# Five routed tiles among the routing steps of the last two batches, and a tile list in three parts

## The diff under test

The list is made in three parts by `schedule(r)`: three tiles once five batches are counted, two more once six are, from full tiles only (a count of at least 256 rows), and the other 18 at the end. The expert steps run on into tile 0; what came after them (`expert_tail` and the two final `ranks`) is spread over tiles 0 to 3 by a function `routing(t, u)` on each engine. The low parts of weight quarters 2 and 3 of tiles 0 to 4 are made by GpSimd (before: of tile 0 only). Tokens are turned through bank 7 and not 6, buffers of the routed tiles lie in columns of batches that are done, and in the expert steps the router logits and the turn of the mix come one unit later on TensorE, behind `gate_experts`.

```diff
+LIVE = 5
+EARLY = (3, 2)
 # sync engine
-            sp.wait_ge(experts_done, 1)
-            load_routed(0)
-            load_biases(0)
-            sp.wait_ge(tiles_done, 1)
-            sp.wait_ge(sent, 16 * ROUTED * BATCHES)
-            for t in range(1, TILES):
-                load_biases(t)
-                load_tokens(sp, t)
-                load_routed(t)
+            def load_round(r, tiles, batches):
+                for t in tiles:
+                    if t == tiles[0]:
+                        sp.wait_ge(owners_listed, r + 1)
+                    load_biases(t)
+                    if t == tiles[0]:
+                        load_routed(t, (0, 1))
+                        sp.wait_ge(rows_listed, r + 1)
+                        sp.wait_ge(sent, 16 * ROUTED * batches)
+                        load_tokens(sp, t)
+                        load_routed(t, (2, 3))
+                    else:
+                        load_tokens(sp, t)
+                        load_routed(t)
+            load_round(0, range(0, EARLY[0]), LIVE)
+            load_round(1, range(EARLY[0], sum(EARLY)), LIVE + 1)
+            load_round(2, range(sum(EARLY), TILES), BATCHES)
 # ScalarE, called after each unit of a routed tile
+            def routing(t, u):
+                if (t, u) == (0, 3):
+                    rows_out(BATCHES - 2, 2)
+                if (t, u) == (1, 1):
+                    gate_exps(BATCHES - 1)
+                    tops_exps(BATCHES - 2)
+                if (t, u) == (1, 2):
+                    gated(BATCHES - 1)
+                if (t, u) == (2, 2):
+                    tops_exps(BATCHES - 1)
+                if (t, u) == (3, 0):
+                    rows_out(BATCHES - 1, 2)
 # VectorE
+                    if U == 0 and s == LIVE + 2:
+                        schedule(0)
...
+            def schedule(r):
+                last, at, first = r == len(EARLY), sum(EARLY[0:r]), r == 0
+                n = TILES - at if last else EARLY[r]
+                over = (ALU.is_gt, C_TILE_ROWS) if last else (ALU.is_ge, C_TILE_ROWS + 1)
+                dve.wait_ge(count_ready, LIVE + r if not last else BATCHES)
...
+                dve.tensor_copy(te_sb[:, at:at + n], r_te[:, 0:n]).then_inc(owners_listed, 1)
...
+                dve.tensor_copy(te_sb[:, TE + at:TE + at + n], r_base[:, 0:n]).then_inc(rows_listed, 1)
...
+            def routing(t, u):
+                if (t, u) == (0, 0):
+                    schedule(1)
+                if (t, u) == (0, 1):
+                    experts_sum(BATCHES - 1)
+                if (t, u) == (0, 3):
+                    gate_hidden(BATCHES - 1)
+                    take_logits(BATCHES - 2)
+                    likeliest(BATCHES - 2, False)
+                if (t, u) == (1, 0):
+                    gate_logits(BATCHES - 1)
+                if (t, u) == (1, 1):
+                    gate_softmax(BATCHES - 1)
+                if (t, u) == (1, 2):
+                    for n in range(SHARED):
+                        mix_in(BATCHES - 1, n, False)
+                if (t, u) == (1, 3):
+                    slots(BATCHES - 2, False)
+                if (t, u) == (2, 1):
+                    take_logits(BATCHES - 1)
+                    likeliest(BATCHES - 1, False)
+                if (t, u) == (3, 0):
+                    slots(BATCHES - 1, False)
+                    schedule(2)
 # GpSimd
+            split_set(W_MO, 0)
+            send(BATCHES - 3)
+            split_set(W_MO + 1, 1)
             pool.wait_ge(x1_out, 32)
             for t in range(TILES):
+                if t == 2:
+                    send(BATCHES - 1)
                 add_results(t)
+                if t + 2 < sum(EARLY):
+                    split_set(W_MO + t + 2, t % 2)
+                if t == 0:
+                    send(BATCHES - 2)
 # TensorE
+            def routing(t, u):
+                if (t, u) == (0, 2):
+                    pe.wait_ge(totals_taken, 2)
+                    gate_experts(BATCHES - 1, True)
+                    mix_logits(BATCHES - 2, False)
+                    mix_rows(BATCHES - 2, False, 2)
+                if (t, u) == (1, 0):
+                    pe.wait_ge(logits_taken, BATCHES - 1)
+                    gate_second(BATCHES - 1)
+                if (t, u) == (1, 2):
+                    pe.wait_ge(gate_logits_done, BATCHES)
+                    ranks(BATCHES - 2, False)
+                if (t, u) == (2, 0):
+                    mix_logits(BATCHES - 1, False)
+                if (t, u) == (2, 2):
+                    mix_rows(BATCHES - 1, False, 4)
+                if (t, u) == (2, 3):
+                    ranks(BATCHES - 1, True)
```

More of the change, by code:

```diff
@@ L222, in program, with done_cols @@
         x1_tok = big[:, 3 * n_reg:4 * n_reg].rearrange("p (t d) -> p t d", d=D)
[L224 to L232, removed]
+        def done_cols(s, c, at, n):
+            assert at + n <= LIVE * SEQ
+            return big[:, s * n_reg + c * TOKENS + at:s * n_reg + c * TOKENS + at + n]
+        xt = [done_cols(i // 4, i // 2 % 2, i % 2 * SUBS * ROW, SUBS * ROW).rearrange("p (u r) -> p u r", u=SUBS)
+              for i in range(XT)]
+        yt = [done_cols(2, 0, i * SUBS * D, SUBS * D).rearrange("p (u d) -> p u d", u=SUBS) for i in range(2)]
+        b2r = [done_cols(3, i // 4, i % 4 * D, D) for i in range(XT)]
+        b1r = done_cols(2, 1, 0, XT * FC).rearrange("p (s f) -> p s f", f=FC)
+        xt_hi, xt_lo = ([a[:, :, i * TILE:(i + 1) * TILE] for i in range(2)] for a in (act_hi, act_lo))
+        U_PS, GL_PS, LG_PS, RANK_PS, U0_PS, TOTAL_PS = (bank[6][:, a:b] for a, b in (
+            (0, 2), (4, 8), (16, 32), (32, 48), (64, 80), (96, 104)))
         take = pieces(small, 0)
@@ L248, in program @@
         r_tiles, r_end, r_begin, r_te, r_base, r_cmp = take(E8), take(E8), take(E8), take(TE), take(TE), take(E8, 8)
-        take = pieces(big, 2 * n_reg)
-        r_past, r_own, r_from = (take(TE, E8) for _ in range(3))
+        r_start, r_more = take(E8), take(E8)
+        r_past, r_own, r_from = (done_cols(2, 1, XT * FC + i * TE * E8, TE * E8).rearrange("p (t e) -> p t e", e=E8)
+                                 for i in range(3))
         block = ctx.enter_context(nc.Block())
@@ L267, in load_tokens, with turn_unit @@
             row = queue.value_load(te_sb[0:1, bass.ds(t + TE, 1)], min_val=0, max_val=SLOTS - TILE)
-            queue.dma_start(xt[:, t % XT, :, :], routed_x[bass.ds(row, TILE), :].rearrange("(u p) r -> p u r", p=P))\
+            queue.dma_start(xt[t % XT][:, :, :], routed_x[bass.ds(row, TILE), :].rearrange("(u p) r -> p u r", p=P))\
                  .then_inc(xt_in[t % XT], 16)
+        def turn_unit(t):
+            return 2 if t in (sum(EARLY) - 1, sum(EARLY)) else 1
         def wait_added(queue, t):
@@ L459, in rows_out, with expert_step @@
                     act.activation(rows[:, :, n, 0:D], bank[7].rearrange("p (t d) -> p t d", d=D), ACT.Copy).then_inc(rows_done, 1)
-            def expert_step(s, experts, gates, routes, last=False):
+            def expert_step(s, experts, gates, routes):
                 for U in range(2 * UNITS):
@@ L474, in expert_step @@
                                            scale=type_w[:, bass.ds(s, 1), 0:1].rearrange("p a b -> p (a b)")).then_inc(ex_first_done, 1)
-                        if not (last and k == 1):
-                            split_hi(W_EX + 2 * s + k + 1, 1 - k, u)
-                    if U == 3 and routes:
+                        split_hi(W_EX + 2 * s + k + 1, 1 - k, u)
+                    if U == 4 and routes:
                         tops_exps(s - 2)
-                    if U == 4 and routes:
                         rows_out(s - 2, routes)
@@ L487, in _ @@
             expert_step(2, True, True, 1)
-            with act.Fori(3, BATCHES - 1) as s:
+            with act.Fori(3, BATCHES) as s:
                 expert_step(s, True, True, 2)
[L490 to L503, removed]
             def tokens_hi(t, slot):
                 act.wait_ge(tokens_ready, t + 1)
-                act.activation(xt_hi[:, slot, :, :], bank[6].rearrange("p (c n) -> p c n", c=DC), ACT.Copy).then_inc(tokens_hi_done, 1)
+                act.activation(xt_hi[slot][:, :, :], bank[7].rearrange("p (c n) -> p c n", c=DC), ACT.Copy).then_inc(tokens_hi_done, 1)
+            def routing(t, u):
[10 more added lines that the diff above has]
+                    rows_out(BATCHES - 1, 2)
             def routed_step(t):
@@ L521, in routed_step @@
                     if t < TILES - 1:
-                        if u == 1:
+                        if u == turn_unit(t + 1):
                             tokens_hi(t + 1, 1 - slot)
                         split_hi(W_MO + t + 1, 1 - slot, u)
+                    routing(t, u)
             tokens_hi(0, 0)
-            for q in range(2, QUARTERS):
-                split_hi(W_MO, 0, q)
             for t in range(TILES):
@@ L772, in likeliest, with slots @@
                 dve.wait_ge(picked_done, b + 1)
```

(130 more changed lines are left out.)

53 lines of the change are left out of this document (18 added, 35 removed).

## The computation

```python
# layer 1: per batch two of four experts, three shared experts, a gate from token 0
expert_out = out_a * wa + out_b * wb
g = softmax(relu(concat([expert_out[:, 0], s0[:, 0], s1[:, 0], s2[:, 0]]) @ gate_w1) @ gate_w2)
m = expert_out*g[:,0] + s0*g[:,1] + s1*g[:,2] + s2*g[:,3]
# then every token goes to the best 2 of 8 routed experts
probs = softmax(m @ Wr.T); top_v, top_i = top_k(probs, 2); top_v /= sum(top_v)
for e in range(8):
    w_e = sum(where(top_i == e, top_v, 0))
    out += (gelu(m @ W1[e].T + b1[e]) @ W2[e].T + b2[e]) * w_e
x = x + out
```

## Where the time went without the edit

| | before |
|---|---|
| median of 3 runs | 1005.88 us (1005.18 to 1006.0) |
| profiled execution: its own time, its span | 1006.27 us, 1004.6 us |
| TensorE busy | 909.0 us (90%) |
| VectorE, ScalarE, GpSimd busy | 579.3, 500.9, 272.8 us |
| mean granted TensorE clock | 0.963 |
| DMA | 135.96 MB, mean 135 GB/s |

### One profiled run, no edit

How to read it: one execution, slowest core, us unless ns; L and a number is a source line. 1 busy time by engine, 2 the same in 40 slices (tenths; PEclk the granted TensorE clock), 3 DMA queues, 4 the chain that set the end, 5 groups by cost and what they waited for, 6 DMA issues and landing times.

```text
span 1004.6 us, 15992 instructions
## 1 busy us (share of the span) xinstructions
PE 909.0 (90%) x5950; PEld 828.4 (82%) x5950; DVE 579.3 (58%) x977; ACT 500.9 (50%) x879; POOL 272.8 (27%) x152
## 2 busy tenths in 40 slices
PE   0379999999999999999999999995499999999995
PEld 0368677788888888889999999994499999999995
DVE  2578433342223233323479888886388778788882
ACT  2352422232233223223455555541498888888882
POOL 1364030010001001001334555553313333333333
PEclk9996999999999999999999999997699999999998
DMA  7122977030004102001554555521788888888862
GB/s 217 65 75 87 253 238 201 1 105 0 0 1 144 55 0 62 23 0 46 163 165 137 182 169 170 178 69 43 233 246 232 228 235 237 235 235 241 230 181 32
DMA packets 56045, 135.96 MB, mean 135 GB/s; under 512 B 9491, under 2 KB 26515, under 8 KB 55988
## 3 DMA queue, kind: packets, MB, share of 16 engines
q1 hardware_dynamic: 42242, 105.69, 34.5%
q0 software_dynamic: 12800, 28.50, 11.9%
q10 hardware_dynamic: 946, 1.03, 0.4%
HBM read 105.40 MB, written 29.79 MB: 135 GB/s over the span
## 4 chain that ended last, share of the span: by engine, by line
PE 77%; DVE 13%; DMA 3%; ACT 2%; issue 2%; POOL 1%; SPq 1%; POOLq 0%; ACTq 0%; DVEq 0%
PE bank L1010 24%; PE bank L1012 23%; PE bank L1011 23%; DVE big L738 2%; DVE w_lo L547 2%; DVE h_lo L553 2%; DVE mix L738 2%; DMA cvec<-in_cond_v 2%; PE bank L1075 1%; PE bank L1329 1%; DVE w_lo L564 1%; DMA routed_x<-rows,small 1%; PE bank L1065 1%; ACT w_hi L348 1%; PE bank L1249 1%
## 5 line engine op out<-in xcount | busy, mean ns | idle before, releaser
L553 DVE SCALAR_TENSOR_TENSOR h_lo<-bank,h_hi 128x512 fp32r<-128x512 f32 x192 | 131.9, 689 | 253.9 <-ACT h_hi L353 253.6
L353 ACT ACTIVATE h_hi<-bank 128x512 fp32r<-128x512 f32 x192 | 114.3, 597 | 328.1 <-PE bank L1012 266.9
L1010 PE MATMUL bank<-act_hi,w_hi 128*128 (+2 forms) x528 | 181.2, 343 | 38.1 <-DVE w_lo L564 37.9
L939 POOL TENSOR_TENSOR w_lo<-raw,w_hi 128x1024 fp32r<-128x1024 f32 x42 | 104.5, 2498 | 406.9 <-ACT w_hi L348 406.8
L1010 PE MATMUL bank<-h_hi,w_hi 128*128 128x256 f32 (+1 forms) x528 | 184.9, 350 | 6.1 <-DVE h_lo L569 3.6
L348 ACT ACTIVATE w_hi<-raw 128x1024 fp32r<-128x1024 f32 x172 | 183.6, 1070 | 0.0
L547 DVE TENSOR_TENSOR w_lo<-raw,w_hi 128x1024 fp32r<-128x1024 f32 x130 | 159.9, 1231 | 37.1 <-ACT w_hi L348 35.6
L1012 PE MATMUL bank<-act_hi,w_lo 128*128 (+2 forms) x528 | 178.5, 338 | 0.0
L1011 PE MATMUL bank<-act_lo,w_hi 128*128 (+2 forms) x528 | 178.4, 338 | 0.0
L1011 PE MATMUL bank<-h_lo,w_hi 128*128 128x256 f32 (+1 forms) x528 | 177.7, 337 | 0.0
L1012 PE MATMUL bank<-h_hi,w_lo 128*128 128x256 f32 (+1 forms) x528 | 177.6, 336 | 0.0
(11 more groups left out here) (175 smaller groups left out, 1487.7 us busy)
## 6 DMA issues: line engine op xcount, KB each, us to landing
raw<-in_w_moe SPq DMA_DIRECT2D x92, 512.0 KB, 4.7
raw<-in_w_ex SPq DMA_DIRECT2D x64, 512.0 KB, 3.9
routed_x<-pad_rows POOLq DMA_DIRECT2D x2, 8385.0 KB, 39.9
raw<-in_w_sh SPq DMA_DIRECT2D x12, 512.0 KB, 4.5
big<-routed_x SPq DMA_DIRECT2D x22, 258.0 KB, 4.3
big<-in_moe_b SPq DMA_DIRECT2D x23, 128.0 KB, 4.7
big<-in_xT SPq DMA_DIRECT2D x4, 512.0 KB, 14.4
raw<-in_w_l SPq DMA_DIRECT2D x4, 512.0 KB, 15.5
```

What stands on the lines that cost most here:

```text
L353: act.activation(h_hi[:, u % RING, :], bank[u % RING][:, :], ACT.Relu).then_inc(hi, 1)
L553: dve.scalar_tensor_tensor(h_lo[:, u % RING, :], bank[u % RING][:, :], 0.0, h_hi[:, u % RING, :].bitcast(F32), ALU.max, ALU.subtract).then ...
L939: pool.tensor_tensor(w_lo[:, slot, c], raw[:, q, :], w_hi[:, slot, c].bitcast(F32), ALU.subtract)\
L1010: pe.matmul(out, a_hi, b_hi, start=start, stop=False, skip_group_check=True)
```

## Forecast, written ahead of the run

TensorE was taken to set the pace on both sides, except in the gap between expert and routed matmuls. 1005.9 - 31 for the gap + 9 for stalls (4 list, 3 in-order waits, 2 ScalarE) = 984 us; 8 in 10 between 975 and 995.

## On the chip

New time over old: 1.0152, so slower.

The changed kernel takes 1021.22 us (median of 4 runs, 1019.71 to 1021.73) against 1005.7 us, 1.0152 times as long (95% interval 1.0139 to 1.0165). The forecast was 984 us.

What follows compares the result with a forecast made beforehand.

Steps and rivals of the forecast that it cites:

- The gap is worth 31 us: Between last expert and first routed matmuls: 26.5 us idle plus 3.2 and 1.2 us of low clock, the most to gain.
- Tokens and weights of tiles 0 to 4 are there in time: Tiles filling the gap: tokens, weights and list need six batches at most, so should be ready when the last expert step ends.
- 4 us of stalls for the list made three times: VectorE, early tiles: list work stands ahead of h_lo, which TensorE needs every 3 us; about 4 us added.
- 3 us for the in-order waits of expert sum, gate and mix: TensorE inside tiles 0 to 4: taking these waits in order adds about 3 us.
- 2 us for ScalarE's table loads and copies: ScalarE, five tiles: Exp table loads and row copies ask about 9 us against 7 us free; 2 us added.
- The clock: TensorE: low clock counted only as 3.2 and 1.2 us within the old gap's 31; no added term in the sum.
- the way to the other side: A dozen routing waits each stall TensorE 3 us and the clock falls: 36 us replace 31, 1011 us; slower: chance 0.03.

## Afterwards

### Why the forecast of 984 us was wrong

**What the main cause is.** The change did fill the gap of about 31 us between the expert steps and the routed tiles, but TensorE waits as long as before, in five pieces: 28.9 us idle from 640 to 800 us where it was 27.5. The waits are for VectorE, late for two reasons of like size: GpSimd's ten splits (subtractions that make low parts of weights) for tiles 0 to 4, eight of them new, stretch its operations (with them cut to 8 of their 1024 columns the kernel took 1004.4 us for 1021.2), and the arithmetic of the list stands ahead of what TensorE needs (without it 1007.3 us). With both taken away it took 991.6 us, 0.9866 of before. What makes the change slower and not merely useless is the clock: each wait is followed by work at the lower of the two levels, 1.2 GHz, and the work of that stretch loses 16.7 us to it where it lost 4.6.

**Which steps failed.** The forecast took 31 us off for the gap and put 9 us on for stalls inside the tiles: 4 for the list, 3 for TensorE's in-order waits, 2 for ScalarE. It put nothing on for the clock. The 4 us for the list and the 3 us for the in-order waits were too small: TensorE's waits for the expert sums, the ranks, the low parts of the tokens and h_lo came to 8.9, 7.5, 6.8 and 4.6 us, 27.8 us in all. And the clock, put at nothing, cost 16.7 us.

**The gap is worth 31 us, which leaves 975 us: borne out.** Idle time and the loss to the clock from 640 to 800 us come to 32.1 us before and 45.6 us after. Taken off the measured times, they leave 973.6 and 975.6 us, and 973.8 us for the kernel with both causes taken away. No kernel without such waits was run, so the floor itself stays an estimate from these numbers.

**Tokens and weights of tiles 0 to 4 are there in time: right at this pace.** No wait of the changed kernel from 640 to 800 us is for a DMA, and the wait of 15.5 us is gone. With both causes taken away one of 3.6 us appears, for a token load behind the stores of the last rows.

**4 us of stalls for the list made three times: too small.** The blocks on VectorE were 3.3, 3.7 and 4.4 us long, as the rows of before suggested. But 4 us is only about what three blocks of 4.3 us are longer than TensorE's unit of 3 us, as if TensorE had a whole unit of slack. It had not: the expert sum, which it takes in order, came behind the block and behind a weight split, and the waits for the sums and for h_lo in tile 3 came to 8.9 and 4.6 us. Taking the arithmetic out gave 13.9 us. With most of it moved behind the sums the kernel was 6.6 us faster, and part of the stall came back at the next waits: that for the tokens rose from 6.8 to 12.1 us.

**3 us for the in-order waits of expert sum, gate and mix: too small, and the overlap with GpSimd missing.** The forecast does not count what GpSimd's work does to VectorE's. The diff moves splits to GpSimd into just these stretches, and the trace of before shows in its own expert steps what that does: there a mix sum of 0.75 us takes 2.78 us while a GpSimd split runs. In the early tiles the mix took 5.85 us and a split of 1.23 us took 4.22. Operations whose first input lies in PSUM kept their length: all 192 h_lo of the shared and expert stages took 0.674 to 0.693 us, at least 16 of them while a GpSimd split ran. The Trainium skill states such a rule ("SBUF — State Buffer", section "Who interferes with whom"): a VectorE instruction with two SBUF inputs contends with a GpSimd instruction that reads SBUF, one with at most one SBUF input outside certain modes does not, and the shared ports are an exclusive lock. By that rule, the trace agrees, and more: in both the 5.85 and the 4.22 us VectorE was held through the second of two GpSimd instructions back to back. The splits on GpSimd were meant to relieve VectorE of 1.23 us each; given back to it for tiles 1 to 4, with 9.8 us more work for VectorE, the kernel was 9.3 us faster.

**2 us for ScalarE's table loads and copies: not there.** The four added table loads of 1.28 us came as foreseen, and TensorE waited 0.2 us in all for ScalarE from 640 to 800 us, which itself stood idle for over 60 us behind TensorE.

**The clock: left out of the sum, and kept only for the way to the other side.** That way had it right in kind ("some 36 us replace the 31" if the waits stall TensorE and the clock falls, for 1011 us), but it counted a dozen stalls of 3 us and no price for the clock itself, and a slower kernel had a chance of 0.03. Five waits of 3.4 to 7.5 us were each followed by several us of work at a granted clock of 0.50 before 1.00 came back. With filler matmuls in the waits and VectorE as late as ever, the loss to the clock fell to 1.7 us and the kernel took 1012.4 us, 8.9 us less. The Trainium skill ("TensorE: Matmul & The Clock Gate", section "HAM oscillation — how this bites in real kernels") describes the same pattern for waits on DMA: a gap in every round makes every round start cold. Here the waits are on VectorE, and the trace agrees. The one long gap of before was followed by one such stretch, the five short ones by five.

The share of the new order of logits and gate in the expert steps was not tried by itself. The spans differ by 14.9 us, of which 13.5 lie between 640 and 800 us, so outside that stretch it can hold little; inside it, its share stays open.

### What to carry to other kernels

- Filling one gap with work that waits in many places can keep the idle time and add the clock: count TensorE's waits, and what it does after each, before counting the gap as won.
- Before work goes to GpSimd to relieve VectorE, look which VectorE operations that take their inputs from SBUF run at the same time; a duration for such an overlap may be in the trace already, here 2.78 against 0.75 us.
- In an in-order engine that others wait for, bookkeeping goes behind what they wait for, and part of it can still come back at the next wait: moved, the list gave back 6.6 us; left out, 13.9 us.

### What the runs showed of the hardware

- A VectorE operation can be held through two GpSimd instructions, not only one: 5.85 us for 0.75 us of work beside 5.22 us of two splits. Operations with one SBUF tensor were held too: `tensor_scalar` on 128x16 took 1.97 us at 675.4 us, beside a split of GpSimd, and 0.17 us at 752.6 us, where GpSimd ran none.
- The indirect DMAs that GpSimd issues did not hold VectorE: at 772.45 us a split of VectorE began 0.09 us behind such an issue and took 1.21 us, and the issue its usual 0.97 us. The other way round the issue took longer: at 744.06 us one began 0.29 us behind a split of VectorE and took 1.81 us, and the next three 0.97 to 0.99.
- Idle TensorE time filled with matmuls whose results are thrown away made the changed kernel 8.9 us faster, through the granted clock; 24 to 56 of them stood in each of five waits. It stayed 1.0070 of the kernel before.
